# Top-2 experts split in two parts, the first computed beside the second layer's gathers

**Profiler page.** One profiled execution on the slowest core, in us unless ns is written; L12 is line 12 of the kernel. 1 busy time (PEld: TensorE's weight loads), 2 busy tenths in 40 slices (PEclk: granted clock), 3 DMA queues, 4 the chain that ended last, 5 costly groups with the idle time before them and its releaser, 6 DMA issues. The chain is left out here.

```text
span 3342.0 us, 50072 instructions
## 1 busy us (share of the span) xinstructions
PE 2751.5 (82%) x13577; PEld 2031.4 (61%) x13577; DVE 2383.2 (71%) x6179; ACT 1319.0 (39%) x3355; POOL 2173.0 (65%) x2178
## 2 busy tenths in 40 slices
PE   7777777988998879987997777777777777699999
PEld 6444445777776645556885455545455555599998
DVE  6887998999999776646676666666666666554443
ACT  7445676777777444440111011111111111245554
POOL 2777777777777544204665777777777777166666
PEclk9999989999999889998998788888788787799999
DMA  6333333333333445535565444444444445343444
GB/s 209 105 105 104 103 103 107 109 109 111 110 111 110 123 119 152 156 119 159 180 210 153 117 137 136 137 137 136 137 137 136 137 137 118 69 61 63 69 67 58
DMA packets 209867, 405.73 MB, mean 121 GB/s; under 512 B 48294, under 2 KB 131839, under 8 KB 209329
## 3 DMA queue, kind: packets, MB, share of 16 engines
q0 software_dynamic: 124624, 303.07, 35.3%
q1 hardware_dynamic: 83136, 97.49, 8.8%
q10 hardware_dynamic: 1824, 1.84, 0.2%
HBM read 316.98 MB, written 88.96 MB: 121 GB/s over the span
## 5 line engine op out<-in xcount | busy, mean ns | idle before, releaser
L819 PE MATMUL bank<-ring_or_weights,normed 128*128 128x257 f32 (+1 forms) x3320 | 1138.7, 449 | 471.8 <-issue 260.6
L819 PEld LDWEIGHTS bank<-ring_or_weights,normed 128*128 128x128 f32 x3320 | 605.8, 213 | 876.3 <-issue 511.6
L776 DVE TENSOR_TENSOR acc_or_weights<-bank,acc_or_weights 128x257 f32 (+1 forms) x1660 | 700.2, 422 | 409.1 <-PE bank L819 371.3
L833 POOL DMA_INDIRECT ring_or_weights<-gather_table,item_other_node x830 | 799.2, 963 | 256.3 <-issue 219.0
L833 POOL DMA_INDIRECT ring_or_weights<-scaled_and_whole_rows,item_other_node x830 | 788.6, 950 | 255.4 <-issue 225.5
L764 DVE TENSOR_SCALAR normed<-iota_row,item_local_node,item_weight 128x128 f32<-128x128 f32 x830 | 296.2, 358 | 5.6 <-issue 5.6
L1139 ACT ACTIVATE acc_or_weights<-iota_row,ring_or_weights 128x128 f32<-128x128 f32 x782 | 284.9, 391 | 7.0
L2368 POOL DMA_INDIRECT out_rows<-normed x112 | 177.9, 1589 | 122.8 <-DVE normed L2243 99.7
L1063 ACT ACTIVATE normed<-normed,edge_records_by_src 128x64 f32<-128x64 f32 x784 | 208.0, 340 | 60.6 <-DVE normed L1038 58.8
L2326 PE MATMUL bank<-normed 128*128 128x128 f32 x1792 | 220.0, 276 | 0.0
L2335 PE MATMUL bank<-acc_or_weights,normed 128*128 x896 | 212.2, 380 | 1.3 <-ACT normed L2302 1.2
(11 more groups left out here) (365 smaller groups left out, 4238.5 us busy)
## 6 DMA issues: line engine op xcount, KB each, us to landing
hidden_rows<-normed SPq DMA_DIRECT2D x49, 512.0 KB, 2.7
ring_or_weights<-gather_table,item_other_node POOLq DMA_INDIRECT x830, 2.8
ring_or_weights<-scaled_and_whole_rows,item_other_node POOLq DMA_INDIRECT x830, 2.8
acc_or_weights<-in_L_ffn_Wd SPq DMA_DIRECT2D x8, 1024.0 KB
acc_or_weights<-in_L_ffn_W SPq DMA_DIRECT2D x16, 512.0 KB, 7.1
hidden_rows<-x_rows SPq DMA_DIRECT2D x7, 896.0 KB
gather_table<-normed SPq DMA_DIRECT2D x24, 258.0 KB, 3.7
normed<-scaled_and_whole_rows SPq DMA_DIRECT2D x24, 256.0 KB, 5.0
```

The costliest lines, as they stand in the source:

```text
L776: v.tensor_tensor(into, sum_bank(l, i)[:, 0:width], into, ALU.add).then_inc(added, 1)
L819: m.matmul(sum_bank(l, i)[:, 0:width], lhsT=hot, rhs=ring[:, i % RING, 0:width], start=True, stop=True).then_inc(sum_made, 1)
L833: g.indirect_dma_start(ring[:, i % RING, 0:D], None, table, IndirectOffsetOnAxis(ap=gidx[:, i:i + 1], axis=0)).then_inc(ring_in[i % RING], 16)
```

**Timings so far.**

| | before |
|---|---|
| median of 3 runs | 3351.13 us (3347.59 to 3354.02) |
| the profiled execution's own time | 3343.78 us |
| its span | 3342.0 us |
| mean granted TensorE clock | 0.918 |
| PE busy | 2751.5 us (82%) |
| DVE busy | 2383.2 us (71%) |
| POOL busy | 2173.0 us (65%) |
| ACT busy | 1319.0 us (39%) |
| second gathers (line 833), 830 issues | 788.6 us busy, 255.4 us idle before them |
| slot additions (line 2368), 112 issues | 177.9 us busy |

**Reference program.**

```python
x = x + gnn0(layernorm(x), src, dst)         # segment sum, batch norm
x = x + ffn0(layernorm(x))                   # 1024 hidden, top-1 of 8 experts
x = x + gnn1(layernorm(x), src, dst, edge_weight)   # weighted segment sum over 100000 edges, 3 products
x = x + ffn1(layernorm(x))

def ffn1(x):                                 # x: [6250, 256]
    gate_logits = x @ Wg + bg + bias         # [6250, 8]
    topk_vals, topk_idx = top_k(gate_logits, 2)
    topk_w = softmax(topk_vals)
    combine = (one_hot(topk_idx, 8) * topk_w[..., None]).sum(axis=1)
    h = relu(einsum('td,edh->teh', x, W1) + b1)      # hidden 512
    y = einsum('teh,ehd->ted', h, W2) + b2
    return einsum('ted,te->td', y, combine)
```

**Modification.** The last experts are computed in two parts. Part one has tiles 0 to 25 with both choices in one list of 59 slots; part two has tiles 26 to 48 in 53 slots. Part one is routed beside items 484 to 553. Its slots start one every six items from item 566; the steps of one slot (gather, turn, products, addition) lie at fixed distances from its start. Steps that fall behind item 829 run on without items, and part two, routed from step 846, follows as a loop. In the first part a slot has one PSUM bank for each of its three stages instead of two. Since both choices of a row may lie in neighbouring slots, each addition waits until the one before has landed. The expert weights are loaded earlier, into space of the row tensor, which now holds four pairs of tiles instead of all; the buffers of the products lose their doubles.

```diff
-SLOTS1 = 2 * SLOTS0
+TA = 26
+TB = T - TA
+SLOTS_A = (2 * TA * P + E1 * (P - 1)) // P
+SLOTS_B = (2 * TB * P + E1 * (P - 1)) // P
+SLOTS1 = SLOTS_A + SLOTS_B
...
+    SLOTS_FROM, BANKS_BESIDE_SLOTS = 480, (0, 1, 4)
...
+    def sum_banks(l, i):
+        if l:
+            return SUM_BANKS[1] if i < SLOTS_FROM else BANKS_BESIDE_SLOTS
+        return SUM_BANKS[0] if i < COUNTED_BY else LATER_BANKS
...
+    XBUFS = 4
...
+    NX, YBUFS = 5, 3
...
+    ROUTE_A, ROUTE_B, SLOT_0, SLOT_EVERY = 484, 846, 566, 6
+    GATHER_AT, TURN_AT, COPY_AT, FIRST_AT, HOLD_AT, BIAS_AT, RELU_AT, SECOND_AT, FINISH_AT, ADD_AT = (
+        -8, -6, -5, 1, -9, 5, 6, 9, 13, 17)
...
+    def slots_due(when, step, i, first, last):
+        at = i - step - SLOT_0 - late_shift(when)
+        u = at // SLOT_EVERY
+        return [u] if at % SLOT_EVERY == 0 and first <= u < last else []
...
+    STEPS_A, STEPS_B = {}, {}
+    for at, step in ((0, ("counts",)), (2, ("count_sums",)), (5, ("offsets",)), (8, ("places",)), (60, ("experts",)),
+                     (64, ("copy",)), (66, ("turn",)), (69, ("rows",))):
+        STEPS_A[at] = step
...
         def beside(i):
...
             heads(i)
+            for l in (1, 2):
+                at = i - route_at(when, l)
+                if at in ROUTE_STEPS[l]:
+                    routing_vector(l, ROUTE_STEPS[l][at])
+            for u in slots_due(when, FINISH_AT, i, 0, SLOTS_A - 1):
+                finish_row(u, regs)
+            for u in slots_due(when, BIAS_AT, i, 0, SLOTS_A):
+                bias_hidden(u, regs)
...
+    def finish_row(u, regs):
+        v.wait_ge(e_mm, SLOTS0 + u + 1)
+        if u >= YBUFS:
+            v.wait_ge(rows_added, 16 * (u - YBUFS + 1))
...
     def gather_slot(i):
         if i < SLOTS1:
+            if i == 0:
+                g.wait_ge(routed, 4)
+                normed_rows_stored(g, TA // G2)
+            if i == SLOTS_A:
+                g.wait_ge(routed, 6)
+                normed_rows_stored(g, HEADS)
             if i >= NX:
                 g.wait_ge(x_tr, T + i - NX + 1)
-                g.wait_ge(f_out, SLOTS0 + i - NX + 1)
-            if i >= SLOTS0:
-                g.wait_ge(routed, 6)
-            g.indirect_dma_start(xg[:, i % NX, :], None, tab2,
-                                 IndirectOffsetOnAxis(ap=from_row[:, i:i + 1], axis=0)).then_inc(ring_in[i % NX], 16)
+                g.wait_ge(f_out, i - NX + 1 + SLOTS0)
+            g.indirect_dma_start(xg[:, i % NX, :], None, tab2[0:(TA if beside_items(i) else T) * P],
+                                 IndirectOffsetOnAxis(ap=from_row[:, i:i + 1], axis=0)).then_inc(slot_in[i % NX], 16)
+
+    def add_rows(u):
+        if u == 0:
+            g.wait_ge(x_stored, 16 * (TOKEN_STORES + TA // G2))
+        if u == SLOTS_A:
+            g.wait_ge(x_stored, 16 * (TOKEN_STORES + HEADS))
+        g.wait_ge(f_out, SLOTS0 + u + 1)
+        if u >= 1:
+            g.wait_ge(rows_added, 16 * u)
+        g.indirect_dma_start(out, IndirectOffsetOnAxis(ap=to_row[:, u:u + 1], axis=0), ys1[:, u % YBUFS, :], None,
+                             bounds_check=N - 1, oob_is_err=False, compute_op=ALU.add).then_inc(rows_added, 16)
+
+    def second_gpsimd(when):
+        def beside(i):
+            for u in slots_due(when, ADD_AT, i, 0, SLOTS_A - 1):
+                add_rows(u)
+            for u in slots_due(when, GATHER_AT, i, 0, SLOTS_A + NX - 1):
+                gather_slot(u)
+
+        aggregate_gpsimd(1, tab[1], beside)
+        for i in range(ITEMS, program_ends(when)):
+            beside(i)
 
     def ffn1_gpsimd():
-        g.wait_ge(routed, 4)
-        normed_rows_stored(g)
-        g.wait_ge(x_stored, 16 * (TOKEN_STORES + HEADS))
-        for i in range(NX - 1):
-            gather_slot(i)
-        for i in range(SLOTS1 + 1):
-            u = i - 1
-            if u >= 0:
-                g.wait_ge(f_out, SLOTS0 + u + 1)
-                if u == SLOTS0:
-                    rows_all_added(g, SLOTS0)
-                g.indirect_dma_start(out, IndirectOffsetOnAxis(ap=to_row[:, u:u + 1], axis=0), ys1[:, u % 4, :], None,
-                                     bounds_check=N - 1, oob_is_err=False, compute_op=ALU.add).then_inc(y_scattered[u % 4], 16)
+        for i in range(SLOTS_A, SLOTS1 + 1):
+            add_rows(i - 1)
             gather_slot(i + NX - 1)
-        rows_all_added(g, SLOTS1)
+        g.wait_ge(rows_added, 16 * SLOTS1)
```

More of the change, by code:

```diff
@@ new lines, in build, with route_buffers @@
+    TILES_OF = (None, (0, TA), (TA, T))
+    SLOTS_OF = (None, (0, SLOTS_A), (SLOTS_A, SLOTS1))
+    def route_buffers(l):
+        tiles, slots = 2 * (TILES_OF[l][1] - TILES_OF[l][0]), SLOTS_OF[l][1] - SLOTS_OF[l][0]
+        if l == 1:
+            pieces = (view(R, 4 * RING * D, 8 * tiles), view(R, 4 * RING * D + 32 * tiles, 8 * tiles),
+                      view(C, FREE_AT + 12 * PART, 8 * slots), view(C, FREE_AT, 2 * RB * P),
+                      view(C, FREE_AT + 8 * PART, 2 * RB * slots), posr[:, 0:P], posr[:, P:P + slots],
+                      posr[:, P + slots:P + 2 * slots])
+        else:
+            pieces = (gidx_f[:, 0:8 * tiles], gidx_f[:, 8 * tiles:16 * tiles], gidx_f[:, 0:8 * slots],
+                      view(R, 0, 2 * RB * P), dloc_f[:, 0:2 * RB * slots], wt_f[:, 0:P], wt_f[:, P:P + slots],
+                      wt_f[:, P + slots:P + 2 * slots])
+        return pieces
@@ L387, in build, with rows_out @@
     y_scattered = [sem(f"expert_rows_scattered{k}") for k in range(4)]
-    def rows_out(l, k, slots):
-        return 16 * (l * len(range(k, SLOTS0, 4)) + len(range(k, slots, 4)))
+    def rows_out(k, slots):
+        return 16 * len(range(k, slots, 4))
     deg_inv = sem("deg_inverted")
@@ L411, in build, with slot_rows_in @@
     f_out = sem("expert_rows_made")
+    rows_added = sem("expert_rows_added")
+    slot_in = [*late_in, *y_scattered[0:2]]
+    in_already = [16 * len(range(k, NGRP, 3)) for k in range(3)] + [rows_out(k, SLOTS0) for k in range(2)]
+    def slot_rows_in(u):
+        return slot_in[u % NX], in_already[u % NX] + 16 * (u // NX + 1)
     body = (P - 1) * EC
@@ L807, in aggregate_tensor @@
     def aggregate_tensor(l, width, beside):
-        nbank = len(SUM_BANKS[l])
+        rows_in = ring2 if l else ring
         for i in range(ITEMS):
+            nbank = len(sum_banks(l, i))
             if l:
@@ L1745, in route_experts @@
     def route_experts(l, row):
-        a = SLOTS0 if l == 2 else 0
+        a = 0
         cmp = gidx[0:1, 0:SLOTS0 * 8].bitcast(F32).rearrange("p (i e) -> p i e", e=8)
@@ L1753, in route_rows @@
     def route_rows(l):
-        to = slice(SLOTS0, SLOTS1) if l == 2 else slice(0, SLOTS0)
+        to = slice(0, SLOTS0)
         v.wait_ge(r_turned, l + 1)
@@ L1776, in route_tensor, with batches_of, batches_done, columns_of @@
         route_turn(l)
+    def batches_of(l):
+        return -(-2 * (TILES_OF[l][1] - TILES_OF[l][0]) // RB)
+    def batches_done(l):
+        return RBATCHES + (batches_of(1) if l == 2 else 0)
+    def columns_of(l):
+        a, b = TILES_OF[l]
+        return slice(2 * a, 2 * b)
+    def both_counts(l):
+        a, b = TILES_OF[l]
+        n = b - a
+        r_in, r_at = route_buffers(l)[0:2]
+        r_in, r_at = [w.rearrange("p (e t) -> p e t", e=8) for w in (r_in, r_at)]
+        who = chosen[:, columns_of(l)]
+        v.wait_ge(best_done, 2 * len([gi for gi in range(HEADS) if pairs[gi][0] < b]))
+        for c in range(2):
+            at = slice(2 * a + c * n, 2 * a + c * n + n)
+            v.tensor_copy(chosen[:, at], best_at1[:, a:b, c])
+            vs.then(v.tensor_scalar(ids[:, at], row_id[:, a:b], 2.0, float(c - 1), ALU.mult, ALU.add))
+        vs.then(v.tensor_tensor(r_in, who.unsqueeze(1).broadcast_to([P, 8, 2 * n]),
+                                iota[:, 0:8].unsqueeze(2).broadcast_to([P, 8, 2 * n]), ALU.is_equal))
+        v.tensor_reduce(r_cnt, r_in, AX.X, ALU.add).then_inc(r_counted, 1)
+        flat_in, flat_at = route_buffers(l)[0:2]
+        vs.then(v.tensor_tensor_scan(flat_at, flat_in, flat_in, 0.0, ALU.add, ALU.max))
+        v.wait_ge(r_counted, l + 1)
+        vs.then(v.tensor_tensor_scan(r_run, r_cnt, r_cnt, 0.0, ALU.add, ALU.max))
+        vs.then(v.tensor_tensor(r_run, r_run, r_cnt, ALU.subtract))
@@ new lines, in both_lane_hots, with both_sums @@
+    def both_lane_hots(l, b):
+        at, n, slots, lo, hi = batch_hots(l, b)
+        v.tensor_tensor(lo, iota[:, :].unsqueeze(1).broadcast_to([P, n, P]),
+                        r_lane[:, at:at + n].unsqueeze(2).broadcast_to([P, n, P]), ALU.is_equal).then_inc(r_hots, 1)
+    def both_sums(l, b):
+        at, n, slots, lo, hi = batch_hots(l, b)
+        m.wait_ge(r_hots, batches_done(l) + b + 1)
+        for c in range(n):
+            last = m.matmul(route_bank(l)[0:slots, 16:16 + P], lhsT=hi[:, c, :], rhs=lo[:, c, :],
+                            start=b == 0 and c == 0, stop=b == batches_of(l) - 1 and c == n - 1)
+        last.then_inc(r_used, 1)
```

(217 more changed lines are left out.)

371 lines of the change are left out of this document (183 added, 188 removed).

**Forecast.** GpSimd was taken to bound the second gathers, and the chain of ordered additions the slots after them: 2980 + 378 + 3 = 3361 us, about 9 more for the median, 3370, less a few for empty slots: 3367 us, range 3315 to 3405.

**After the run.** The edit hardly moved the run time (+0.22%).

The changed kernel takes 3358.38 us (median of 28 runs, 3352.89 to 3363.86), the kernel before 3351.94 us (28 runs, 3345.71 to 3356.0). The ratio is 1.0022, with an interval of 1.0016 to 1.0027: slower by a fifth of a per cent, though 59 of the 112 slots now start beside the items and 42 of them are finished there.

The account below looks back on a forecast made before the run.

Parts of the forecast that it names:

- GpSimd bounds the stage of the items, and every slot put there is paid in issues: Second gathers: GpSimd has no room; 46 slot gathers (58 us) and 42 additions (80 us) move the last item to 2980 us.
- TensorE fits beside the items: Beside the items: TensorE gets 3.9 us more in a group of six items and should still fit.
- The order of the additions takes the gain back: After the items: each addition waits for the landing before; 70 links of 5.4 us, above TensorE's 3.9, make 378 us.
- the word "then": Within one link: wake 0.7 us, issue 1.6 us, landing 3.1 us counted from the issue's end, together 5.4 us.
- The proof offered: Last addition of the kernel before: issued by 3338.6, span 3342.0, taken to show the landing counts from the issue's end.
- The alternative that the prediction named: Chain at the end: landing overlaps the issue, a link costs 4.2 us, kernel ends near 3285 us; faster had 0.25.
- The additions after the items all run at the pace of the chain: After the items: 17 additions of the first part and 53 of the second, 70 links at 5.4 us each.
- The sum: Whole kernel: last item at 2980, plus 378 for the chain, plus 3, gives 3361 us.
- the term added last: After the 3361 us sum: about 9 us more for the median over the profiled span, giving 3370.
- The few us taken off for empty slots: End of the sum: 3370 less a few us for empty slots that land at once; forecast 3367 us.

**Why the time rose where slots had left the end.**

The main cause is that each addition to the output rows waits until the one before has landed. With three additions in flight instead, in three tensors, so that two thirds of the sums are missing from the output, the changed kernel took 3297.6 us, a ratio of 0.9861 to the kernel before, where the kernel as changed has 1.0022: the order costs about 54 us, and the rest of the change would have been worth 1.4%. The same wait, put alone into the kernel before, took it from 3346.7 to 3441.6 us (a single run). The whole balance, estimated from the two traces: 42 slots of 3.86 us and about 40 us of routing left the end (202 us), the chain added 0.9 us to each of 70 slots there (63 us), which makes 139 us net where the traces differ by 132, and the items grew by 147 us.

One link, read from the chain of waits of the changed kernel (start us, us, what):

```profile
3129.00 3.91 DMA out_rows<-edge_positions,normed
3132.91 0.02 issue
3132.93 0.02 POOLq L2654
3132.95 0.04 issue
3132.99 0.03 POOLq L2655
3133.02 0.55 issue
3133.57 0.02 POOLq L2643
3133.59 0.19 issue
3133.78 3.88 DMA out_rows<-edge_positions,normed
```

and GpSimd's own rows in the same time (start us, duration us, idle before it and what ended it):

```profile
3129.00 1.60 POOL L2655 DMA_INDIRECT out_rows<-edge_positions,normed  x1 [1.78 <-DMA out_rows<-edge_positions,normed]
3130.90 0.99 POOL L2644 DMA_INDIRECT normed<-gather_table,normed  x1 [0.30 <-issue]
3133.78 1.58 POOL L2655 DMA_INDIRECT out_rows<-edge_positions,normed  x1 [1.89 <-DMA out_rows<-edge_positions,normed]
```

The landing takes 3.9 us from the start of the issue, and the engine needs 0.87 us more to start the next: 4.78 us, against 3.73 us of TensorE work in a slot at the end. Neither the issue nor the gather of the next slot lengthens the link; both lie inside the landing. The Trainium skill, "DMA: Bandwidth & Descriptors", section "Rules for kernel authors", says that an accumulating DMA must wait for the semaphore of an earlier one on the same bytes, or an addition can be lost. No run here shows a lost addition. The experiment kept the additions that were in flight together in separate tensors.

Now the prediction, point by point.

**GpSimd bounds the stage of the items, and every slot put there is paid in issues: right.** It was said that 46 gathers and 42 additions would lengthen the stage by 138 us. It grew by 147 us from first item to last: 46 gathers of 1.25 us and the 41 additions before the last item at 1.91 us make 136, and 11 were not foreseen. They lie in the gathers of the items themselves, which took 963 ns in the mean instead of 950 (about 11 us over 825 of them; before, then after):

```profile
L833 POOL DMA_INDIRECT ring_or_weights<-scaled_and_whole_rows,item_other_node x822 | 780.9, 950 | 250.4 <-issue 220.5 <-PE bank L819 29.9
...
L886 POOL DMA_INDIRECT ring_or_weights<-scaled_and_whole_rows,item_other_node x825 | 794.6, 963 | 251.5 <-issue 223.8 <-PE bank L871 24.1 <-DVE edge_positions L2530 2.4
```

With the additions beside the items left out the kernel took 3273.8 us, about 79 us less, which is all of their 80 us. Four of the issues in the changed kernel, 1.25 or 1.9 us apart, with no idle time but the 0.30 us between issues:

```profile
2701.50 0.94 POOL L2644 DMA_INDIRECT normed<-gather_table,normed  x1 [0.30 <-issue]
2702.74 0.95 POOL L886 DMA_INDIRECT ring_or_weights<-scaled_and_whole_rows,item_other_node  x1 [0.30 <-issue]
2704.00 1.61 POOL L2655 DMA_INDIRECT out_rows<-edge_positions,normed  x1 [0.30 <-issue]
2705.92 0.98 POOL L886 DMA_INDIRECT ring_or_weights<-scaled_and_whole_rows,item_other_node  x1 [0.30 <-issue]
```

**TensorE fits beside the items: right.** It is busy 82 us of 100 there at a granted clock of 0.90, before the slots start 77 of 100 at 0.80. With the additions beside the items left out, a group of six items and a slot took 8.76 us instead of some 10.7, and TensorE was busy 92% at 0.98.

**The order of the additions takes the gain back: right in mechanism, wrong in size.** A link was priced at 5.4 us: 0.7 for the wake of GpSimd, 1.6 for the issue and then 3.1 for the landing. The step that failed is the word "then". The landing was counted from the end of the issue; the profile counts it from the start. After the end of the issue it took 2.3 us more (3.91 - 1.60), not 3.1, and the wake 0.87 us. A link is 4.76 us (60 of them from 3067.8 to 3353.6 us), so 5.4 was 0.6 us too much. The proof offered was the last addition of the kernel before, issued by 3338.6 us where the span ends at 3342.0. But the end of a span dates no landing. In the changed kernel the last addition starts at 3353.6 us, the span goes on to 3360.9, and the DMA rows from 3352 us on show that it had nothing to move and landed 2.7 us after its start, near 3356.3:

```profile
DMA packets 288, 0.00 MB, mean 0 GB/s; under 512 B 288, under 2 KB 288, under 8 KB 288
...
out_rows<-edge_positions,normed POOLq DMA_INDIRECT x1, 2.7
```

The last addition of the kernel before shows the same 288 packets and 2.7 us: from 3337.0 us it had landed near 3339.7, not at 3342.0. The alternative that the prediction named, a landing that overlaps the issue, had the overlap right and the sizes too small: its link of 4.2 us leaves 3.5 for the landing beside a wake of 0.7, where 3.9 and 0.87 were measured.

**The additions after the items all run at the pace of the chain: wrong for the first ten.** It was said that 70 links of one price follow the items. The first ten took from 2994.9 to 3067.8 us, 7.3 us each. What held them in that stretch (us in total, times, longest):

```profile
POOL out_rows L2655 <- DVE edge_positions L2530: 39.6, 8, 9.8
...
POOL out_rows L2655 <- DMA out_rows<-edge_positions,normed: 3.6, 2, 1.8
```

They waited for their rows, not for a landing. VectorE and TensorE run the last heads and the whole second routing in that stretch, and the slots come between. Only the routing of the first part was hidden; about 25 us (73 - 10 x 4.76) of the second stayed on the path. With three additions in flight the same stretch looked the same, with the ten additions from 2989.3 to 3058.7 us, so it is a cost of its own. That it is the routing is read from the rows; no run moved the second routing.

**The sum.** The forecast was 2980 + 378 + 3 = 3361 us for the span, and the span is 3360.9 us. That is luck, by errors that cancel: 15 us too little up to the first link, 19 us too much for the 70 links (60 x 4.76 + 73 = 359 instead of 378), 4 us too little at the end. What put the forecast time itself off is the term added last: 9 us for the median over the profiled span. It came from a single execution of the kernel before, 3343.78 us, which was faster than each of the 28 others (3345.71 and more); after the change the median is 2.5 us below the span. The few us taken off for empty slots "that land at once" have no ground either, since the one that ended the kernel took 2.7 us. So the forecast was slower by 0.45%, at 3367 us, and the measured ratio is half of that. The range of 3315 to 3405 us held it.

**What the change won.** Slots beside the items cost 3.2 us of GpSimd's time instead of 4.8 us in the chain. With none beside them the kernel took 3434.2 us, about 80 us more. Against the kernel before the same slots win little, since there they cost 3.86 us each at the end, and the 60 slots that run at the pace of the chain went from that to 4.76 us, 54 us.

**What to carry to other kernels.**

Before many small accumulating transfers are put into an order in which each waits for the last, compare the landing plus the wake of the issuing engine with the work of one step: here 4.76 us against 3.8 us, paid by every step that stayed, while the gain came from the steps that moved. Keep the transfers that may meet apart (first and second choices in lists of their own, or separate targets) so that several can be in flight. The kernel before keeps the choices in lists of their own, but no run here joins that with slots beside the items; separate targets would still have to be summed, at a cost that was not measured. A stage bound by issues was lengthened here by each issue put beside it, in full, though TensorE had room.

**What the runs showed of the hardware that had not been expected.**

An indirect addition of 128 rows of 1 KB had landed 3.9 us after the start of its issue on GpSimd, so 2.3 us after the end of the 1.6 us issue; the last one, with nothing to move and none in flight beside it, still took 2.7 us.

GpSimd's issues were stretched where VectorE ran wide comparisons and other operations on two operands in SBUF. In the changed kernel (start us, duration us):

```profile
2439.58 1.22 DVE L1918 TENSOR_TENSOR rows_then_acc_or_weights<-iota_row,normed 128x1024 f32<-128x1024 f32 x1
2439.71 1.91 POOL L886 DMA_INDIRECT ring_or_weights<-scaled_and_whole_rows,item_other_node  x1 [0.30 <-issue]
...
2447.99 1.23 DVE L1918 TENSOR_TENSOR rows_then_acc_or_weights<-iota_row,normed 128x1024 f32<-128x1024 f32 x1
2448.43 1.61 POOL L886 DMA_INDIRECT ring_or_weights<-scaled_and_whole_rows,item_other_node  x1 [0.30 <-issue]
```

The issue takes 0.95 us elsewhere; from 2400 to 2515 us, with the routing beside the items, its mean was 1014 ns, before 946. Of the 91 issues between 2400 and 2520 us, 31 ran at the same time as such a VectorE instruction for more than 0.2 us; 12 of these took more than 1.05 us, and none of the other 60 did (0.99 us at most). The run with only that routing beside the items had them 7.6 us longer in all. The Trainium skill, "SBUF — State Buffer", section "Who interferes with whom", says that a VectorE instruction with two inputs in SBUF contends with GpSimd's reads, and infers that the making of descriptors is spared. The first part agrees with these rows, where the issue took up to 1.91 us. On the second they decide nothing, since this gather also reads its row indices from SBUF. That the VectorE instruction is the cause is argued from the overlap alone, for no run left it out.
